# First batch dense around the routed blocks, routed rows added into the output by the transfer

## The chip, the cores and the metric

The kernel runs on one core of a Trainium2 chip. A core has five engines with queues of their own: PE (TensorE, matrix products and transposes), DVE (VectorE), ACT (ScalarE), POOL (GpSimd) and SP (SyncE, which here only issues transfers), and 16 DMA engines. The engines wait for each other by semaphores alone; every one works its own instructions in program order. The metric is the time of one execution on the device in microseconds, as the median of several runs.

## The reference, cut to what matters

A cross-attention layer and behind it a mixture of experts, on x of 4 batches x 256 rows x 128, all in float32:

```
x = x + xattn(layernorm(x), ctx, mask)            # 16 heads of 8, 64 keys a batch
n = layernorm(x)
p = softmax(n @ Wg + bg)                          # 8 experts
top_idx = top_k(p, 2);  s = p * one_hot(top_idx);  s = s / (s.sum() + 1e-8)
h = gelu(n @ W1[e] + b1[e])                       # 128 -> 512, for each expert e
x = x + sum over e of (h @ W2[e] + b2[e]) * s[e]  # 512 -> 128
```

Only two of the eight experts count for a row, so a kernel may either work out all experts for a row (dense) or send the row to its two experts (routed).

## The kernel before, in words

The rows are held as 8 tiles of 128; a batch is two tiles. **Attention** goes batch by batch; behind it come the residual (`residual`, x1), the second norm (`second_norm`, x2n, its reciprocal root on POOL in `second_rstd`), the turn of the normed rows on PE (`turn_x2`), the gate products (`gates`), and on DVE the two largest gates (`choose`), which PE and DVE turn into places (`ranks`, `places`): the row of a list, sorted by expert, to which each normed row goes.

Three batches (RB = 3, 0 to 2) are **routed**. POOL sends each of their rows twice (`send`, L486), with an indirect transfer for each tile and choice, so 12 in all, into the DRAM tensor x_slots, where each expert has its stretch. A row carries its own number behind its 128 values (ROW = 132). When all twelve have landed, SP loads the first 256 rows of each expert (8 blocks, L361), and five further blocks whose expert comes out of a table of counts (DYN, L365); their weights are copied by POOL (`dynamic_weights`, L513). So there are 13 routed blocks of 256 rows (NB). The last batch is **dense**: all 8 experts for its 256 rows, 8 blocks.

The FFN works through these 21 blocks in an order written out by hand: `STEPS` (L69), first LEAD = 3 dense blocks, then the 13 routed ones, then the 5 other dense ones. Each step has two half-steps j; in each, PE makes 256 hidden columns (`up`), four half-steps ahead (RING = 4), ACT works Gelu on them (`gelu`) and casts the high half (`hid_high`), DVE subtracts for the low half (`hid_low`), and PE multiplies by the second weights (`down`), with three products for one, since a float32 is split in two parts. Behind a step come the bias on DVE (`bias_y`), the turn on PE (`turn_y`) and `take_y`, which stands two steps behind: for a dense block it adds the weighted rows into x1, for a routed one it copies them to one of four y_rows buffers. A routed block's rows are turned on PE (`turn_slots`) and split on DVE (`split_x`) three steps ahead of their use.

For each routed block, POOL sends the y_rows by two indirect transfers into the DRAM tensor y_slots (L526), at the row's number for its first or second choice; nothing waits between these but for a free buffer. When all 26 have landed, SP reads y_slots back in two loads (L369, L370), POOL weights the first choice's rows with the gate shares, adds them to x1, weights the second choice's and adds those (L533 to L541), and SP stores the result. The dense batch is stored last (L375). The weights' splitting in two parts (`split_weights`, L472) also runs on POOL: experts 0 to 4 during attention, 5 to 7 behind the sends. The gate shares of all rows are worked out once, with Exp on ACT between the attention's last step and the first Gelu (L644) and five small operations on DVE in the FFN's first steps (`shares`, L915).

## Time and profile before

| | |
|---|---|
| time of the runs | 168.86 us median of 3 (167.44 to 169.74) |
| time of the profiled execution | 169.31 us, its span 167.4 us |
| PE busy | 133.9 us, 80% of the span |
| DVE / ACT / POOL busy | 121.7 / 90.8 / 100.8 us |
| DMA | 19.15 MB, 114 GB/s mean |

The profile is of one execution on the chip. "Busy" is the time in which an engine works an instruction; a wait counts as idle. The chain of waits follows the end of the execution back: at each step to what released it. A timeline lists an engine's instructions in order of time, with the idle time before them in brackets and what ended it. A transfer's landing is counted from its issue. "Span" is first to last instruction; the time of a run includes what lies around it.

### The profile page before, as it was taken

How to read it: one execution, taken by the hardware profiler on the slowest of the kernel's cores; microseconds unless marked ns; L12 is line 12 of the kernel's file. 1: busy time of each engine (PE TensorE's matmuls, PEld its weight loads, DVE VectorE, ACT ScalarE, POOL GpSimd, SP SyncE). 2: the span in 40 equal slices, each digit the busy share in tenths (PEclk: the TensorE clock that was granted, in tenths of full speed). 3: DMA queues.
4: the chain of work that ended last, by engine and by line, in shares of the span. 5: the costliest groups of instructions: out<-in, count | busy, mean ns of one | idle time of the engine just before them, and what ended most of it. 6: DMA issues, size and time to landing. Idle time of an engine off the chain costs nothing.

```text
span 167.4 us, 2694 instructions
## 1 busy us (share of the span) xinstructions
PE 133.9 (80%) x835; PEld 114.8 (69%) x835; DVE 121.7 (73%) x302; ACT 90.8 (54%) x204; POOL 100.8 (60%) x131
## 2 busy tenths in 40 slices
PE   4859649997878893669995798999999999998500
PEld 3634438665756772548994797999999999998400
DVE  5698885849799989744379589888768886777600
ACT  3138728484653521104966077667777778888000
POOL 7874989999082273657996420256446565660590
PEclk9999956999999998555699699999999999999975
DMA  4505999995000010001474899401000000004104
GB/s 138 121 16 105 258 339 333 343 338 180 2 0 0 0 36 32 32 32 48 105 176 97 298 419 417 184 28 39 27 28 25 28 25 4 0 2 136 56 0 127
DMA packets 19273, 19.15 MB, mean 114 GB/s; under 512 B 1953, under 2 KB 17100, under 8 KB 18618
## 3 DMA queue, kind: packets, MB, share of 16 engines
q1 hardware_dynamic: 16834, 11.57, 24.2%
q0 software_dynamic: 2048, 7.24, 12.3%
q10 hardware_dynamic: 376, 0.16, 0.3%
q8 instruction: 7, 0.11, 0.3%
q14 instruction: 8, 0.07, 0.1%
HBM read 7.82 MB, written 6.42 MB: 85 GB/s over the span
## 4 chain that ended last, share of the span: by engine, by line
PE 48%; DVE 24%; POOL 10%; issue 6%; DMA 4%; ACT 4%; POOLq 1%; DVEq 0%
PE bank L1238 16%; PE bank L1252 14%; PE bank L1025 4%; DVE sumT L770 4%; DVE nmax L754 3%; PE bank L1076 3%; DMA xnT<-y_slots 3%; POOL x_slots L492 2%; DVE x_mem L693 2%; DVE k_blk L960 2%; PE bank L1036 2%; DVE nm_cols L763 2%; PE bank L1219 2%; PE bank L1207 2%; PE bank L1061 1%
## 5 line engine op out<-in xcount | busy, mean ns | idle before, releaser
L526 POOL DMA_INDIRECT y_slots<-y_rows,probs_mem x26 | 25.6, 983 | 26.0 <-DVE y_rows L947 21.4
L960 DVE TENSOR_TENSOR k_blk<-bank,k_blk 128x512 fp32r<-128x512 f32 x42 | 28.7, 684 | 8.0 <-ACT k_blk L659 8.0
L654 ACT ACTIVATE bank<-bank,bias_cols 128x256 f32<-128x256 f32 x64 | 25.9, 446 | 15.5 <-PE bank L1238 15.1
L1252 PE MATMUL bank<-k_blk,w_hl 128*128 128x256 f32 x192 | 30.5, 297 | 4.2 <-DVE k_blk L960 3.9
L1252 PEld LDWEIGHTS bank<-k_blk,w_hl 128*128 128x128 f32 x192 | 25.6, 196 | 6.7 <-issue 5.5
L659 ACT CAST k_blk<-bank 128x512 fp32r<-128x512 f32 x42 | 25.1, 601 | 0.0
L479 POOL TENSOR_TENSOR w_hl<-w_raw,w_hl 128x512 fp32r<-128x512 f32 x16 | 20.0, 1272 | 0.0
L1238 PE MATMUL bank<-x_hi,w_hl 128*128 128x256 f32 x64 | 16.7, 328 | 0.0
L492 POOL DMA_INDIRECT x_slots<-x2n,place x12 | 11.8, 987 | 7.3 <-DVE place L826 4.4
L1076 PE MATMUL bank<-probs_mem,v_blk 128*128 128x256 f32 x64 | 15.5, 383 | 0.1
L1238 PE MATMUL bank<-xT_hi,w_hl 128*128 128x256 f32 x64 | 15.2, 300 | 0.0
L1076 PEld LDWEIGHTS bank<-probs_mem,v_blk 128*128 128x128 f32 x64 | 11.6, 190 | 2.4 <-issue 1.3
L754 DVE TENSOR_REDUCE nmax<-bank 128x8 f32<-128x512 f32 x16 | 10.5, 685 | 3.6 <-PE bank L1036 3.6
L1238 PEld LDWEIGHTS bank<-x_hi,w_hl 128*128 128x128 f32 x64 | 12.7, 223 | 0.0
L931 DVE CAST xT_hi<-bank 128x256 fp32r<-128x256 f32 x13 | 5.5, 423 | 9.2 <-PE bank L1207 9.2
L582 ACT CAST q_st<-bank 32x256 fp32r<-32x256 f32 x16 | 5.8, 362 | 10.8 <-PE bank L1047 10.5
L1238 PEld LDWEIGHTS bank<-xT_hi,w_hl 128*128 128x128 f32 x64 | 11.5, 198 | 0.0
L589 ACT ACTIVATE probs_mem<-bank 128x512 f32<-128x512 f32 x16 | 8.9, 598 | 3.8 <-PE bank L1061 3.5
L654 ACT ACTIVATE bank<-bank,bias_dyn 128x256 f32<-128x256 f32 x20 | 8.1, 444 | 4.2 <-PE bank L1238 4.2
L1238 PE MATMUL bank<-x_lo,w_hl 128*128 128x256 f32 x32 | 10.0, 314 | 0.0
L476 POOL TENSOR_SCALAR w_hl<-w_raw 128x512 fp32r<-128x512 f32 x16 | 9.6, 617 | 0.2
L1036 PE MATMUL bank<-k_blk,q_st 97*128 97x256 f32 x32 | 7.8, 333 | 2.4 <-ACT k_blk L611 1.3
(176 smaller groups left out, 304.8 us busy)
## 6 DMA issues: line engine op xcount, KB each, us to landing
w_raw<-in_L_ffn_W SPq DMA_DIRECT2D x16, 256.0 KB, 5.8
x_slots<-blank SPq DMA_DIRECT2D x1, 3300.0 KB, 16.1
q_st<-w_hl POOLq DMA_DIRECT2D x2, 1024.0 KB, 5.6
w_dyn<-w_hl POOLq DMA_DIRECT2D x2, 1024.0 KB, 7.7
probs_mem<-x_slots SPq DMA_DIRECT2D x13, 132.0 KB, 2.4
w_last<-w_hl POOLq DMA_DIRECT2D x1, 1024.0 KB, 8.9
x_mem<-in_x SPq DMA_DIRECT2D x2, 256.0 KB, 4.1
y_slots<-y_rows,probs_mem POOLq DMA_INDIRECT x26, 2.2
```

The costliest lines, as they stand in the source:

```text
L476: pool.tensor_scalar(w_hl[:, e, 0, c], w_raw[:, e, 1, c], 1.0, 1.0, ALU.mult, ALU.mult).then_inc(whi_ready[e], 1)
L479: pool.tensor_tensor(w_hl[:, e, 1, c], w_raw[:, e, 1, c], w_hl[:, e, 0, c].bitcast(F32), ALU.subtract).then_inc(wlo_ready[e], 1)
L492: pool.indirect_dma_start(x_slots[0:ENT * BS], bass.IndirectOffsetOnAxis(ap=place[:, t, k:k + 1], axis=0), x2n[:, t, k, :], None).then_inc ...
L526: pool.indirect_dma_start(y_slots[:], bass.IndirectOffsetOnAxis(ap=x_in[:, n, s, P:P + 1].bitcast(U32), axis=0), y_rows[:, n % 4, s, :], N ...
L654: act.activation(bank[j % RING][:, cols], bank[j % RING][:, cols], ACT.Gelu_apprx_tanh, bias=b1_of(st, c0 + k)).then_inc(gelu_done, 1)
L659: act.copy(hid_hi[:, j % RING, :], bank[j % RING][:]).then_inc(hid_split, 1)
L754: dve.tensor_reduce(nmax[:, TB * b + t, 8 * half:8 * half + 8], bank[half][:].rearrange("p (a k) -> p a k", k=SK), AX.X, ALU.max, negate=T ...
L960: dve.tensor_tensor(hid_lo[:, j % RING, :], bank[j % RING][:], hid_hi[:, j % RING, :].bitcast(F32), ALU.subtract).then_inc(lo_ready, 1)
L1036: ins = pe.matmul(bank[half][:, gg * 256:(gg + 1) * 256], q_st[0:EXT + 1, g, t * P:(t + 1) * P], k_blk[0:EXT + 1, g, b, :, :].rearrange("p ...
L1076: ins = pe.matmul(bank[4 + b % 2][:, gg * S:(gg + 1) * S], v_blk[:, b, pair * P:(pair + 1) * P], probsT[:, b % 2, pair, :], start=(pair % ...
L1238: ins = pe.matmul(bank[j % RING][:, k * BS:(k + 1) * BS], weights_of(st, a)[:, w], x, start=(m == 0), stop=(m == 2))
L1252: ins = pe.matmul(bank[5 - st % 2][:, 0:BS], weights_of(st, a)[:, w], h[:, j % RING, k * BS:(k + 1) * BS], start=(c0 + k == 0 and m == 0), ...
```

## The change

The dense batch is now batch 0, whose normed rows are ready first, and batches 1 to 3 are routed. Seven dense blocks stand ahead of the routed ones (LEAD = 7), the eighth behind. The first products stand directly behind the attention loop on PE, and what is left of routing for batches 1 to 3 (`ranks`, `turn_x2`, `gates`, `project(3)`, the table) is put between the half-steps of the first steps. All weights are split on POOL ahead of the sends, their low halves in pieces of 256 columns.

The routed rows carry their gates along: `attach` (POOL) writes a row's chosen gate value and its eight sorted ones behind the row's number (ROW = 140). When the slots are loaded, DVE takes differences for all 26 half blocks (`row_differences`), ACT works Exp on them (`row_exps`), and DVE makes the shares (`row_shares`).

There is no y_slots any more. SP stores x1 of the routed batches into the output; POOL multiplies each block's y_rows by the rows' shares and adds them into the output with two indirect transfers that add (compute_op). Since two blocks can hold the same output row, the adds of a block wait until both of the block before have landed (`y_added`).

```diff
-    ROW = P + 4
+    ROW = P + 2 + E + 2
-    LEAD = 3
+    LEAD = 7
...
@@ sync
+            for b in range(1, B):
+                t = slice(TB * b, TB * (b + 1))
+                sp.wait_ge(x1_ready, b + 1)
+                sp.dma_start(out_t[:, t, :], x1[:, t, :]).then_inc(x1_sent, 16)
             sp.wait_ge(sent, 16 * TOP * RT)
...
-            for r in range(4):
-                sp.wait_ge(y_sent[r], 32 * len(range(r, NB, 4)))
-            sp.dma_start(y_first, y_slots[0:CAP].rearrange("(t p) d -> p t d", p=P)).then_inc(ld_first, 16)
-            sp.dma_start(y_second, y_slots[CAP:2 * CAP].rearrange("(t p) d -> p t d", p=P)).then_inc(ld_second, 16)
-            for h in range(2):
-                sp.wait_ge(out_ready, h + 1)
-                sp.dma_start(out_t[:, RT // 2 * h:RT // 2 * (h + 1), :], y_out[:, RT // 2 * h:RT // 2 * (h + 1), :]).then_inc(stored, 16)
             sp.wait_ge(y_summed, TB * E)
-            sp.dma_start(out_t[:, RT:T, :], x1[:, RT:T, :]).then_inc(stored_last, 16)
-            sp.wait_ge(stored, 32)
+            sp.dma_start(out_t[:, 0:TB, :], x1[:, 0:TB, :]).then_inc(stored_last, 16)
+            sp.wait_ge(y_added, 32 * NB)
...
@@ gpsimd
-                for k, c in enumerate((slice(0, HID), slice(HID, HID + CW))):
-                    pool.wait_ge(whi_ready[e], k + 1)
+                for k in range((HID + CW) // BS):
+                    c = slice(k * BS, (k + 1) * BS)
+                    pool.wait_ge(whi_ready[e], k * BS // HID + 1)
...
+            def attach(b):
+
+                t = slice(TB * b, TB * (b + 1))
+                pool.wait_ge(cand_ready, b + 1)
+                link(pool.tensor_scalar(x2n[:, routed(b), :, P + 1], cand[:, t, 1, 0:TOP], 1.0, 1.0, ALU.mult, ALU.mult))
+                link(pool.tensor_scalar(x2n[:, routed(b), :, P + 2:P + 2 + E], cand[:, t, 1, :].unsqueeze(2).to_broadcast([P, TB, TOP, E]),
+                                        1.0, 1.0, ALU.mult, ALU.mult))
...
-            for e in range(1, 4):
+            for e in range(1, 5):
                 split_weights(e)
             second_rstd(0)
-            split_weights(4)
+            split_weights(5)
+            split_weights(6)
             second_rstd(1)
+            split_weights(7)
+            second_rstd(2)
             pool.wait_ge(ids_ready, 1)
             pool.wait_ge(blanked, 16)
-            send(0)
-            second_rstd(2)
-            send(1)
+            attach(1)
+            send(1, range(1))
             second_rstd(3)
+            send(1, range(1, TB))
+            attach(2)
             send(2)
-            for e in range(5, E):
-                split_weights(e)
+            attach(3)
+            send(3)
...
             for n in range(NB):
                 pool.wait_ge(y_copied, n + 1)
+                if n == 0:
+                    pool.wait_ge(row_share, 1)
+                link(pool.tensor_tensor(y_rows[:, n % 4, :, :], y_rows[:, n % 4, :, :],
+                                        row_gate[:, 2 * n:2 * n + 2, 0:1].to_broadcast([P, 2, D]), ALU.mult))
+                if n:
+                    pool.wait_ge(y_added, 32 * n)
+                else:
+                    pool.wait_ge(x1_sent, 16 * RB)
                 for s in range(2):
-                    pool.indirect_dma_start(y_slots[:], bass.IndirectOffsetOnAxis(ap=x_in[:, n, s, P:P + 1].bitcast(U32), axis=0),
-                                            y_rows[:, n % 4, s, :], None, bounds_check=TOP * CAP - 1, oob_is_err=False).then_inc(y_sent[n % 4], 16)
...
+                    pool.indirect_dma_start(out_rows, bass.IndirectOffsetOnAxis(ap=x_in[:, n, s, P:P + 1].bitcast(U32), axis=0),
+                                            y_rows[:, n % 4, s, :], None, bounds_check=T * P - 1, oob_is_err=False,
+                                            compute_op=ALU.add).then_inc(y_added, 16)
...
@@ scalar
+            def row_exps():
+
+                act.wait_ge(row_less, 1)
+                act.activation(row_gate[:], row_gate[:], ACT.Exp).then_inc(row_exp_done, 1)
+
             for j in range(UNITS):
                 gelu(j)
+                if j == 0:
+                    x2T_of(2)
+                if j == 4:
+                    x2T_of(3)
                 if j >= 1:
                     hid_high(j - 1)
+                if j == 2 * LEAD + 5:
+                    row_exps()
...
@@ vector
             choose(1)
+            second_norm(2)
             normed_values(3)
             places(1)
-            second_norm(2)
+            choose(2)
             residual(3)
-            choose(2)
...
+            def row_differences():
+
+                for n in range(NB):
+                    dve.wait_ge(ld_slots[n], 16)
+                dve.tensor_tensor(row_gate[:], rows_in[:, :, P + 1:P + 2 + E], rows_in[:, :, P + 2:P + 3].to_broadcast([P, 2 * NB, 1 + E]),
+                                  ALU.subtract).then_inc(row_less, 1)
+
+            def row_shares():
+
+                dve.wait_ge(row_exp_done, 1)
+                count(dve.tensor_reduce(row_sum[:], row_gate[:, :, 1:1 + E], AX.X, ALU.add))
+                link(dve.tensor_tensor(row_norm[:], row_gate[:, :, 1], row_gate[:, :, 2], ALU.add))
+                link(dve.scalar_tensor_tensor(out=row_norm[:], in0=row_sum[:], scalar=1e-8, in1=row_norm[:], op0=ALU.mult, op1=ALU.add))
+                link(dve.reciprocal(row_norm[:], row_norm[:]))
+                dve.tensor_tensor(row_gate[:, :, 0], row_gate[:, :, 0], row_norm[:], ALU.mult).then_inc(row_share, 1)
...
+                    if j == 2 * LEAD + 4:
+                        row_differences()
+                    if j == 2 * LEAD + 6:
+                        row_shares()
...
@@ tensor
             up(0)
-            table_count()
-            for j in range(1, RING):
-                up(j)
+            up(1)
+            ranks(1)
+            turn_x2(2)
+            up(2)
+            gates(2)
+            up(3)
+            project(3)
```

Where instructions stand now. First POOL behind the attention's last norms (rstd is the second norm's reciprocal root; x_slots<-x2n are the sends; w_hl<-w_raw the weights' splitting). Before, the last two batches' sends and what follows them:

```order
L492 DMA x_slots<-x2n,place 6144x132 x4
L407 TENSOR_SCALAR rstd<-mv 128x2
L408 TENSOR_TENSOR rstd<-rstd,minus_half 128x2
L492 DMA x_slots<-x2n,place 6144x132 x4
L476 TENSOR_SCALAR w_hl<-w_raw 128x512 x2
L479 TENSOR_TENSOR w_hl<-w_raw,w_hl 128x512 x2
```

Now, from the last root ahead of the sends (batch 2's) to the second batch's sends:

```order
L408 TENSOR_TENSOR rstd<-rstd,minus_half 128x2
L491 TENSOR_SCALAR x2n<-cand 128x4
L492 TENSOR_SCALAR x2n<-cand 128x4x8
L501 DMA x_slots<-x2n,place 6144x140 x2
L407 TENSOR_SCALAR rstd<-mv 128x2
L408 TENSOR_TENSOR rstd<-rstd,minus_half 128x2
L501 DMA x_slots<-x2n,place 6144x140 x2
L491 TENSOR_SCALAR x2n<-cand 128x4
L492 TENSOR_SCALAR x2n<-cand 128x4x8
L501 DMA x_slots<-x2n,place 6144x140 x4
```

The splitting has moved ahead of the sends, the first batch's sends stand around batch 3's root, and two small operations stand ahead of each batch's sends.

Second, POOL's last part. Before (w_last is the last copied weights; out_y in the other piece is the kernel's output):

```order
L517 DMA w_last<-w_hl 128x2048
L526 DMA y_slots<-y_rows,probs_mem 1536x128 x26
L533 TENSOR_TENSOR xnT<-xnT,share 128x768
L536 TENSOR_TENSOR x<-x,xnT 128x768
L533 TENSOR_TENSOR x_mem<-x_mem,share 128x768
L541 TENSOR_TENSOR x_mem<-x,x_mem 128x384 x2
```

Now, the copy of the last weights and the first two of 13 blocks, which all look alike:

```order
L530 DMA w_last<-w_hl 128x2048
L540 TENSOR_TENSOR y_rows<-y_rows,row_gate 128x256
L547 DMA out_y<-y_rows,probs_mem 1024x128 x2
L540 TENSOR_TENSOR y_rows<-y_rows,row_gate 128x256
L547 DMA out_y<-y_rows,probs_mem 1024x128 x2
```

The four groups of products and sums behind the transfers are gone; in their place a product stands ahead of each pair of transfers.

Third, DVE in the step ahead of the first routed copy; k_blk is the hidden part's low half, y_sb the bias step, y_rows the routed copy, xT_hi and xT_lo the split of a slot:

```order
L990 TENSOR_TENSOR row_gate<-probs_mem 128x234
L981 TENSOR_TENSOR k_blk<-bank,k_blk 128x512
L968 COPY y_rows<-bank 128x256
L952 CAST xT_hi<-bank 128x256
L954 TENSOR_TENSOR xT_lo<-bank,xT_hi 128x256
L981 TENSOR_TENSOR k_blk<-bank,k_blk 128x512
L960 TENSOR_SCALAR y_sb<-bank,bias_cols 128x256
L996 TENSOR_REDUCE row_sum<-row_gate 128x26
L997 TENSOR_TENSOR row_norm<-row_gate 128x26
L998 SCALAR_TENSOR_TENSOR row_norm<-row_sum,row_norm 128x26
L999 RECIPROCAL row_norm<-row_norm 128x26
L1000 TENSOR_TENSOR row_gate<-row_gate,row_norm 128x26
```

The rows of row_gate, row_sum and row_norm are new; between the first of them and the sum lies ACT's one Exp, which ACT works behind the cast of the half-step before. In the kernel before the like stood once, for all rows, in the FFN's first steps.

## Rows read from the trace of the kernel before

**Rows 1.** Chain of waits, its end: start us, duration us, what.

```profile
147.00 0.42 DVE y_rows L947
149.46 2.09 DMA y_slots<-y_rows,probs_mem
151.57 4.87 DMA xnT<-y_slots
```

**Rows 2.** Timeline of SP's queue: start, duration us, engine, line, operation, out<-in, count.

```profile
80.98 3.98 SPq L361 DMA_DIRECT2D probs_mem<-x_slots  x8
...
163.94 0.49 SPq L375 DMA_DIRECT2D out_y<-x  x1
```

**Rows 3.** Timeline of POOL around the sends; in brackets idle before, and its releaser.

```profile
67.67 1.04 POOL L492 DMA_INDIRECT x_slots<-x2n,place  x1 [3.11 <-DVE place L826]
...
72.56 0.19 POOL L407 TENSOR_SCALAR rstd<-mv 128x2 f32<-128x2 f32 x1
72.84 0.72 POOL L408 TENSOR_TENSOR rstd<-rstd,minus_half 128x2 f32<-128x2 f32 x1
...
77.41 0.95 POOL L492 DMA_INDIRECT x_slots<-x2n,place  x1 [0.30 <-issue]
78.67 0.96 POOL L492 DMA_INDIRECT x_slots<-x2n,place  x1 [0.30 <-issue]
```

**Rows 4.** Timeline of POOL, last block's transfer into y_slots.

```profile
148.18 0.98 POOL L526 DMA_INDIRECT y_slots<-y_rows,probs_mem  x1 [0.80 <-DVE y_rows L947]
```

**Rows 5.** Transfers by issue: out<-in, queue, count, us to landing.

```profile
probs_mem<-x_slots SPq DMA_DIRECT2D x13, 132.0 KB, 2.4
...
y_slots<-y_rows,probs_mem POOLq DMA_INDIRECT x26, 2.2
...
out_y<-x_mem SPq DMA_DIRECT2D x2, 192.0 KB, 2.1
x_slots<-x2n,place POOLq DMA_INDIRECT x12, 2.3
```

**Rows 6.** DMA packets from 107 to 136 us, then from 136 to 151.6.

```profile
DMA packets 516, 0.84 MB, mean 29 GB/s; under 512 B 303, under 2 KB 306, under 8 KB 512
...
DMA packets 322, 0.03 MB, mean 2 GB/s; under 512 B 320, under 2 KB 320, under 8 KB 320
```

**Rows 7.** Timeline of DVE: batch 1's places, first routed copies.

```profile
67.20 0.19 DVE L826 TENSOR_REDUCE place<-place_of 128x4 uint32<-128x32 f32 x1
...
106.71 0.42 DVE L947 COPY y_rows<-bank 128x256 f32<-128x256 f32 x1
107.87 0.42 DVE L931 CAST xT_hi<-bank 128x256 fp32r<-128x256 f32 x1 [0.74 <-PE bank L1207]
...
108.67 0.68 DVE L960 TENSOR_TENSOR k_blk<-bank,k_blk 128x512 fp32r<-128x512 f32 x1
...
110.26 0.41 DVE L947 COPY y_rows<-bank 128x256 f32<-128x256 f32 x1
```

**Rows 8.** Timeline of ACT: table load at the FFN's start, one half-step.

```profile
78.08 1.28 ACT L654 ACT_TABLE_LOAD   x1
...
106.62 0.60 ACT L659 CAST k_blk<-bank 128x512 fp32r<-128x512 f32 x1
107.65 0.81 ACT L654 ACTIVATE bank<-bank,bias_cols 128x256 f32<-128x256 f32 x2 [0.43 <-PE bank L1238]
```

**Rows 9.** Timeline of PE: first slot's turn, longest stall, last turn.

```profile
84.33 0.38 PE L1207 MATMUL bank<-ident,probs_mem 128*128 128x128 f32 x2
...
93.14 1.19 PE L1252 MATMUL bank<-k_blk,w_hl 128*128 128x256 f32 x4 [2.94 <-DVE k_blk L960]
...
157.86 0.41 PE L1219 MATMUL bank<-ident,y_sb 128*128 128x128 f32 x2 [0.97 <-DVE x L953]
```

**Rows 10.** Groups of POOL by form: line, operation, shapes, count | busy us, mean ns.

```profile
L479 POOL TENSOR_TENSOR w_hl<-w_raw,w_hl 128x512 fp32r<-128x512 f32 x16 | 20.0, 1272 | 0.0
...
L533 POOL TENSOR_TENSOR xnT<-xnT,share 128x768 f32<-128x768 f32 x1 | 1.5, 1465 | 6.1 <-DMA xnT<-y_slots 6.1
```

205 lines of the change are left out of this document (108 added, 97 removed).

## The prediction

> **What bounds the kernel now.** I read the chain of waits from its end first. It names what the last 20 us wait for, and that isn't TensorE: the last routed rows are copied out at 147.0, POOL's transfer of them into y_slots lands at 149.46 + 2.09 = 151.55, and SP reads y_slots back (4.87 us) [rows 1]; behind it POOL weights and adds, and SP's timeline has the last store's issue at 163.94 [rows 2]; a store lands after 2.1 us [rows 5], so the span's end at 167.4 lies 1.4 us behind a last landing. Then POOL's timeline, around the sends of the normed rows into x_slots [rows 3] and around the transfers into y_slots [rows 4], since both stand in the change's path; then the transfers' own times [rows 5]; then DVE, ACT and PE for the distance from "routed rows loaded" to "routed rows computed" [rows 7 to 9].
>
> **What is taken away.** From 151.55 to the end are 15.9 us; all but the 1.4 us of the ending, so 14.5 us, go: the read-back, four POOL steps and the stores behind them. Against that I set what the new order puts between the sends and the last add. The FFN starts earlier (first products behind the attention instead of behind the last batch's routing), but that helps only if the routed rows, not PE, don't decide the end. So the sum goes along the routed rows.
>
> **Step 1: the sends.** Batches 1 to 3 are routed instead of 0 to 2, so all twelve sends now stand behind the first routed batch's places. In the kernel before, the places that released the second four were done at 67.20 + 0.19 = 67.39 [rows 7]; they were batch 1's, as the first four are now. The norm of batch 2 stands ahead of them now, and weight splits run on POOL in that stretch; I take 68.3, and 68.6 for the first send (0.28 us later, as 67.67 behind 67.39 [rows 3]). Eleven distances of 1.26 us (77.41 to 78.67 [rows 3]) are 13.9. In between lie one reciprocal root (0.19 and 0.72 with gaps, about 1.1 [rows 3]) and a wait of about 0.5 for batch 3's statistics, and two attach steps of two small operations, 0.5 us each by the 0.19 of that first step: the last send starts at 68.6 + 13.9 + 1.1 + 0.5 + 1.0 = 85.1. It lands 2.3 later [rows 5], at 87.4; before, 78.67 + 2.3 was SP's first slot load at 80.98 [rows 2, 3]. That load lands 2.4 later [rows 5]: the first slot is turned at 90.0, against 84.33 [rows 9]. PE, with seven dense blocks in hand, comes to this turn in the fifth; whether it is there a little before or after doesn't matter. Four of the twelve sends hid under the attention before; that is what is lost here.
>
> **Step 2: to the first routed rows.** The turn of slot 0 stands ten half-steps ahead of the first y_rows copy in both kernels (three steps ahead of use, two behind). Before, 84.33 to 106.71 + 0.42 = 107.13 [rows 7, 9], 22.8 us, with a PE stall of 2.94 behind the gate shares in it [rows 9], whose operations now stand earlier: 19.9.
>
> **Step 3: the gates of the rows.** They are now worked out per slot, with an Exp on ACT between two Gelus, in the half-step ahead of the first copy. The kernel before changes ACT's table between Exp and Gelu for 1.28 us [rows 8]. Now there are two such loads more; I take it that the first doesn't wait for the Exp's input. Undisturbed, from the end of a hidden cast to the end of the y_rows copy of the next half-step are 106.62 + 0.60 = 107.22 to 110.26 + 0.41 = 110.67, 3.45 us [rows 7, 8]. Now: 1.45 until DVE begins the low half (107.22 to 108.67), 1.0 for it and the bias (108.67 to 110.26 without the second low half's 0.6), 0.4 for the differences, 0.45 for the Exp (as long as half a Gelu pair of 0.81), 1.28 for the load back (the first load hides under DVE's 2.9), a pair of Gelus 0.81, cast 0.60, low half 0.6, copy 0.41: 7.0 us, so some 3.6 more. PE has no other work in that time: everything of its ring behind it waits for the same ACT. First copy: 90.0 + 19.9 + 3.6 = 113.5. The shares stand one low half ahead of the next copy. From copy to copy DVE takes 107.13 to 110.26, 3.1, with 0.74 of waiting for PE's turn [rows 7], which is there already now; without that and the low half, and with five small operations of about 0.2 and their gaps (1.2; the places take 0.19 [rows 7]), they come 3.0 later, at 116.5. POOL's product of 128x256 has no row; 1465 ns for 768 columns with a broadcast and 1272 for 512 without [rows 10] bound it between 0.49 and 0.64: 0.55, and with the waits around it the first add starts 1.2 later, at 117.7.
>
> **Step 4: the adds, one block after the other.** This is the term that decides. The transfers into y_slots never waited for each other; now the first of a block's two waits until both of the block before have landed. A cycle is: from the landing to the first issue, 1.28 from first to second issue (148.18 to 149.46 [rows 1, 4]), and from the second issue to its landing. For the first piece the bounds are 0.28 (sends behind a compute step [rows 3]) and 0.80 (behind a y_rows copy, with a DMA just ended on POOL [rows 4]); ahead of the new wait stands a product, as ahead of the sends a root, so 0.35. For the landing, a plain transfer of this kind gives 2.1 below (the last takes 2.09 [rows 1]) and, if the rows of out were first read and only then written, 2.1 + 2.4 = 4.5 above, with a slot load as the reading [rows 5]; it is nearest to the plain one, whose issue and landing it shares, so 2.6. The five last blocks hardly carry rows: up to 136 us sixteen transfers moved 0.84 MB, behind it ten moved 0.03 [rows 6]; they get 2.2. So eight cycles of 4.2 and four of 3.8: 48.8 us, where PE delivers twelve blocks in 147.0 - 106.7 = 40.3 [rows 1, 7]. The last block's first add starts at 166.5, its second lands at 166.5 + 1.28 + 2.2 = 170.0, end of the span 171.4.
>
> The adds are one case of a page's rule. The Trainium skill ("Collectives: The Full Stack", section "The bandwidth ceiling: the fold count and why AG ≠ RS ≠ AR") says that a transfer that adds reads two sources for each piece, and so moves about half as fast. By "DMA: Bandwidth & Descriptors", section "Anatomy of one DMA — SWDGE (gpsimd) path", some 2.0 us of a transfer are fixed; with 64 KB over 436 GB/s behind them, 0.15 us more, the two pages together would make the landing an estimated 2.3, and the sum 2.4 us less than mine. The trace agrees with the fixed part (2.1 to 2.3 for all these transfers [rows 5]); of an add it shows nothing.
>
> **Elsewhere.** The split's low half in 256 columns instead of 512 costs POOL starts and lies under the attention's waits; the blank fill of x_slots grows by 8 columns in 132 and is needed 30 us later; three stores of x1 go out from SP's queue ahead of the slot loads while SP waits for the sends, each issued in about 0.5 [rows 2]. The eighth dense block and its store end far ahead of the adds: 147.0 to PE's last turn at 157.86 [rows 1, 9] was 10.9 us for five dense blocks, now it is one, behind a last routed copy at 113.5 + 40.3 = 153.8.
>
> **Sum.** 171.4 of span; the profiled execution took 169.31 for 167.4, 1.9 around it, and lies 0.45 above the median of 168.86: 171.4 + 1.9 - 0.45 = 172.9, **173.0 us**.
>
> **Rivals.** *The adds land like plain transfers.* Cycle 0.28 + 1.28 + 2.1 = 3.66, twelve 43.9, end 117.7 + 43.9 + 1.28 + 2.1 + 1.4 = 166.4, time 167.9: no change. For it speaks that 2.1 is nearly all fixed; against it the additional read. *The adds are much slower.* A landing of 3.2 or more costs 8 x 0.6 = 4.8 us: from 178 us on; with 4.5 and 0.80 the cycle is 6.6 and the sum 173.0 + 8 x 2.4 + 4 x 0.45 = 194. For it: the issue on POOL (0.98 us) may also grow, which counts twice in a cycle. *The adds keep up with PE* (the other sign). If a cycle is no longer than PE's block of 40.3 / 12 = 3.36, PE paces the end: 117.7 + 40.3 + 1.28 + 2.1 + 1.4 = 162.8, time 164.2. It decides from a cycle of 3.45 down (165.5 us). For it: POOL's product and its wait may lie wholly under the landing; against it: 1.28 and 2.1 alone are 3.38.
>
> **How the numbers follow.** 2% is about what a measurement of this kernel can tell from no change: below 165.5 faster, above 172.2 slower. My forecast, adds at 3.8 to 4.2 a block with the first at about 117.7, gets 0.46 (own range 169 to 177; 0.26 of it above 172.2, 0.20 within). Plain landings 0.16 (no change); much slower adds 0.16 (slower); adds that keep up 0.22 (faster). So faster 0.22, no change 0.36, slower 0.42. The range of 164 to 182 leaves out about half of the last case and the upper part of the third.
>
> **What would show it.** In the changed kernel: the first slot's turn near 90; two table loads on ACT with PE idle some 4 us around 106 to 112; POOL's first add near 118; from there a distance of about 4 us between the blocks' first issues, POOL waiting for a landing and not for y_rows; PE done 10 us and more before the end. I am wrong if POOL waits for y_rows in that stretch (the adds keep up), if the sends end much earlier than 87, or if the distance is 5 us.

## The result, and the profile after

The changed kernel takes 205.44 us, the median of 4 runs (204.96 to 206.67), against 168.58 us for the kernel before on the same chip (167.44 to 169.74): 1.220 times as long, with a 95% interval of 1.209 to 1.230. The forecast was 173.0 us with a range to 182. The profiled execution's span is 204.8 us, where the forecast had 171.4; the 33.4 us between are what has to be explained.

| | before | forecast of after | after |
|---|---|---|---|
| span of the profiled execution, us | 167.4 | 171.4 | 204.8 |
| first send behind the first routed batch's places | 67.67 | 68.6 | 76.46 |
| first slot turned on PE | 84.33 | 90.0 | 98.08 |
| first transfer of routed rows made (after: the first add) | | 117.7 | 127.10 |
| from there to the last block's first transfer, twelve blocks | | 48.8 | 70.3 |
| from there to the end | | 4.9 | 7.4 |

The three lower rows carry the miss: 9.4 us until the first add, 21.5 in the chain of adds, 2.5 behind it; together 33.4.

The chain of waits has changed its owner. Of before, PE held 48% of the chain; of after, DMA holds 21% and POOL 19% (share of the span by engine, from part 4 of the page). "issue" is time in which the engine waited for nothing that the profile shows; SPq, POOLq and DVEq are work of an engine's instruction queue. First the row of before, then the two of after:

```profile
PE 48%; DVE 24%; POOL 10%; issue 6%; DMA 4%; ACT 4%; POOLq 1%; DVEq 0%
```

```profile
DMA 21%; POOL 19%; issue 16%; PE 15%; DVE 14%; SPq 8%; ACT 3%; POOLq 2%; DVEq 0%
DMA out_y<-y_rows,probs_mem 18%; POOL out_y L547 10%; POOL x_slots L501 5%; PE bank L1083 4%; PE bank L1134 4%; SPq L368 3%; DVE nmax L772 3%; SPq L371 3%; DVE nm_cols L781 2%; SPq L372 2%; DMA probs_mem<-x_slots 2%; DVE sumT L788 2%; DVE x_mem L711 2%; PE bank L1094 1%; PE bank L1119 1%
```

The chain's rows from the last send on (start, us, what):

```profile
93.40 2.28 DMA x_slots<-x2n,place
...
127.10 1.70 POOL out_y L547
129.10 3.13 DMA out_y<-y_rows,probs_mem
133.06 1.57 POOL out_y L547
134.94 3.17 DMA out_y<-y_rows,probs_mem
138.94 1.57 POOL out_y L547
...
193.88 2.71 DMA out_y<-y_rows,probs_mem
197.41 1.58 POOL out_y L547
198.99 1.87 POOLq L74
```

From 127.10 on there is nothing on the chain but POOL making an adding transfer, that transfer landing and some 0.8 us until POOL makes the next, block after block. It answers [rows 1], where one transfer, one read-back and POOL's sum made the end. One cycle in detail, on POOL's timeline (start, us; in brackets the idle time before, and its releaser):

```profile
133.06 1.57 POOL L547 DMA_INDIRECT out_y<-y_rows,probs_mem  x1 [1.73 <-DMA out_y<-y_rows,probs_mem]
134.94 1.56 POOL L547 DMA_INDIRECT out_y<-y_rows,probs_mem  x1 [0.30 <-issue]
135.96 1.19 POOL L540 TENSOR_TENSOR y_rows<-y_rows,row_gate 128x256 f32<-128x256 f32 x1
138.94 1.57 POOL L547 DMA_INDIRECT out_y<-y_rows,probs_mem  x1 [1.79 <-DMA out_y<-y_rows,probs_mem]
...
191.99 1.58 POOL L547 DMA_INDIRECT out_y<-y_rows,probs_mem  x1 [1.34 <-DMA out_y<-y_rows,probs_mem]
...
197.41 1.58 POOL L547 DMA_INDIRECT out_y<-y_rows,probs_mem  x1 [1.32 <-DMA out_y<-y_rows,probs_mem]
199.30 1.56 POOL L547 DMA_INDIRECT out_y<-y_rows,probs_mem  x1 [0.30 <-issue]
```

With rows, first issue to second issue takes 134.94 - 133.06 = 1.88 us, the second's landing 3.17 us (the chain's row), and from the landing, 138.11, to the next first issue 0.83: 5.88 in all. A block without rows takes 197.41 - 191.99 = 5.42, its landing being 2.71. Making one such transfer takes POOL 1.56 us where a plain one took 0.98 [rows 4]. POOL's product (1.19 us) lies under the landing and costs nothing there.

Ahead of the chain, four places answer to [rows 2] and [rows 7 to 9]. SP's slot loads, DVE's differences of the rows, ACT's Exp between two table loads, and PE's turn of slot 0 and its stall, all of after (timelines, one engine each):

```profile
95.69 7.21 SPq L368 DMA_DIRECT2D probs_mem<-x_slots  x8
104.56 9.51 SPq L372 DMA_DIRECT2D probs_mem<-x_slots  x5
```

```profile
117.84 0.40 DVE L990 TENSOR_TENSOR row_gate<-probs_mem 128x234 f32<-128x234 f32 x1 [2.48 <-DMA probs_mem<-x_slots]
121.96 0.41 DVE L968 COPY y_rows<-bank 128x256 f32<-128x256 f32 x1
```

```profile
112.93 1.28 ACT L671 ACT_TABLE_LOAD   x1
118.28 0.40 ACT L671 ACTIVATE row_gate<-row_gate 128x234 f32<-128x234 f32 x1 [4.07 <-DVE row_gate L990]
118.69 1.28 ACT L661 ACT_TABLE_LOAD   x1
```

```profile
98.08 0.44 PE L1257 MATMUL bank<-ident,probs_mem 128*128 128x128 f32 x2 [0.20 <-DMA probs_mem<-x_slots]
122.09 1.65 PE L1304 MATMUL bank<-k_blk,w_hl 128*128 128x256 f32 x6 [5.10 <-DVE k_blk L981]
```

The eight loads of static slots take SP 7.21 us to issue instead of 3.98 [rows 2], the five others 9.51; DVE waits 2.48 us for the last of them, and PE idles 5.10 us ahead of the first routed copy at 121.96. TensorE's granted clock is 0.82 of full speed on the mean against 0.90; the page shows it at 0.5 (1.2 of 2.4 GHz) in the last seven of forty slices, from 169 us on, when PE has waited for the chain of adds for most of the time.

### The profile page after: what moved, and what is told of

Read it like the earlier page. It is cut to its first block, busy times and chain, and to the rows that moved or that the text cites. A ratio compares the mean times of both kernels' runs of the same rounds, so it can differ in the third digit from the quotient of the medians.

```text
span 204.8 us, 2753 instructions
## 1 busy us (share of the span) xinstructions
PE 139.8 (68%) x835; PEld 119.7 (58%) x835; DVE 122.3 (60%) x307; ACT 93.5 (46%) x206; POOL 121.6 (59%) x161
## 3 DMA queue, kind: packets, MB, share of 16 engines
q1 hardware_dynamic: 15282, 11.09, 18.8%
## 4 chain that ended last, share of the span: by engine, by line
DMA 21%; POOL 19%; issue 16%; PE 15%; DVE 14%; SPq 8%; ACT 3%; POOLq 2%; DVEq 0%
DMA out_y<-y_rows,probs_mem 18%; POOL out_y L547 10%; POOL x_slots L501 5%; PE bank L1083 4%; PE bank L1134 4%; SPq L368 3%; DVE nmax L772 3%; SPq L371 3%; DVE nm_cols L781 2%; SPq L372 2%; DMA probs_mem<-x_slots 2%; DVE sumT L788 2%; DVE x_mem L711 2%; PE bank L1094 1%; PE bank L1119 1%
## 5 line engine op out<-in xcount | busy, mean ns | idle before, releaser
L547 POOL DMA_INDIRECT out_y<-y_rows,probs_mem x26 | 40.9, 1574 | 25.9 <-DMA out_y<-y_rows,probs_mem 17.8
L1304 PE MATMUL bank<-k_blk,w_hl 128*128 128x256 f32 x192 | 33.2, 315 | 7.5 <-DVE k_blk L981 7.3
L661 ACT ACTIVATE bank<-bank,bias_cols 128x256 f32<-128x256 f32 x64 | 26.2, 449 | 20.7 <-PE bank L1288 20.6
L1304 PEld LDWEIGHTS bank<-k_blk,w_hl 128*128 128x128 f32 x192 | 27.8, 211 | 10.1 <-DVE k_blk L981 6.6
L540 POOL TENSOR_TENSOR y_rows<-y_rows,row_gate 128x256 f32<-128x256 f32 x13 | 15.0, 1152 | 22.7 <-DVE row_gate L1000 22.7
L480 POOL TENSOR_TENSOR w_hl<-w_raw,w_hl 128x256 fp32r<-128x256 f32 x32 | 22.3, 732 | 0.0
L1269 PE MATMUL bank<-ident,y_sb 128*128 128x128 f32 x42 | 9.2, 305 | 15.6 <-issue 15.6
L968 DVE COPY y_rows<-bank 128x256 f32<-128x256 f32 x13 | 5.4, 417 | 22.5 <-DMA out_y<-y_rows,probs_mem 22.5
L1134 PE MATMUL bank<-probs_mem,v_blk 128*128 128x256 f32 x64 | 18.1, 429 | 0.1
L1134 PEld LDWEIGHTS bank<-probs_mem,v_blk 128*128 128x128 f32 x64 | 13.4, 219 | 3.3 <-issue 1.6
L1269 PEld LDWEIGHTS bank<-ident,y_sb 128*128 128x128 f32 x42 | 5.2, 152 | 16.9 <-issue 16.9
L590 ACT CAST q_st<-bank 32x256 fp32r<-32x256 f32 x16 | 5.8, 363 | 13.3 <-PE bank L1105 13.0
```

What stands on the lines that cost most here:

```text
L480: pool.tensor_tensor(w_hl[:, e, 1, c], w_raw[:, e, 1, c], w_hl[:, e, 0, c].bitcast(F32), ALU.subtract).then_inc(wlo_ready[e], 1)
L540: link(pool.tensor_tensor(y_rows[:, n % 4, :, :], y_rows[:, n % 4, :, :], row_gate[:, 2 * n:2 * n + 2, 0:1].to_broadcast([P, 2, D]), ALU.m ...
L547: pool.indirect_dma_start(out_rows, bass.IndirectOffsetOnAxis(ap=x_in[:, n, s, P:P + 1].bitcast(U32), axis=0), y_rows[:, n % 4, s, :], Non ...
L661: act.activation(bank[j % RING][:, cols], bank[j % RING][:, cols], ACT.Gelu_apprx_tanh, bias=b1_of(st, c0 + k)).then_inc(gelu_done, 1)
L1134: ins = pe.matmul(bank[4 + b % 2][:, gg * S:(gg + 1) * S], v_blk[:, b, pair * P:(pair + 1) * P], probsT[:, b % 2, pair, :], start=(pair % ...
L1269: ins = pe.transpose(bank[7][:, at:at + P], y_sb[:, st % 2, k * P:(k + 1) * P], ident[:])
```

## The experiments

Times stand beside the kernel before on the same chip, whose median was 168.5 to 168.9 us. Spans and places in time are those of one profiled execution of each kernel. That of after was the longest of its four (span 204.8; the others 203.1 to 203.9), so gains read from spans come out one to two us larger than those of the medians; where that matters, both are given.

### Four versions of the routed rows' way out

The change does two things to a routed block's transfer: it adds, and it waits for the block before. Three kernels complete the square. The first keeps the waits and drops the adding:

```diff
-                                            y_rows[:, n % 4, s, :], None, bounds_check=T * P - 1, oob_is_err=False,
-                                            compute_op=ALU.add).then_inc(y_added, 16)
+                                            y_rows[:, n % 4, s, :], None, bounds_check=T * P - 1, oob_is_err=False).then_inc(y_added, 16)
```

> The changed kernel, with the rows of each block written over the output's rows instead of added to them, and every wait kept (left out: the adding, so the routed part replaces the residual and the later of two blocks wins). Theory A, the adding transfer itself is dear: POOL falls back from 1.57 us to about 0.98 us for making one transfer and the landing from 3.15 to about 2.2 us, so a cycle is 0.77 + 1.28 + 2.2 = 4.25 us with data and about 3.9 us without, 12 cycles take 49 us instead of 70.3, and the time falls from 205.4 to about 183 us. Rival B, the wait for a landing is dear whatever the transfer does: cycles stay at 5.4 to 5.9 us and the time stays above 200 us.

187.55 us (ratio to before 1.121, interval 1.087 to 1.154), span 185.9. POOL's timeline (first issues of two neighbouring blocks) and its group of these transfers (count | busy us, mean ns | idle before, releasers):

```profile
131.23 1.00 POOL L547 DMA_INDIRECT out_y<-y_rows,probs_mem  x1 [1.41 <-DMA out_y<-y_rows,probs_mem]
132.54 0.97 POOL L547 DMA_INDIRECT out_y<-y_rows,probs_mem  x1 [0.31 <-issue]
135.61 1.00 POOL L547 DMA_INDIRECT out_y<-y_rows,probs_mem  x1 [1.44 <-DMA out_y<-y_rows,probs_mem]
```

```profile
L547 POOL DMA_INDIRECT out_y<-y_rows,probs_mem x26 | 25.8, 990 | 22.5 <-DMA out_y<-y_rows,probs_mem 16.0 <-issue 5.6 <-POOL y_rows L540 0.9
```

A cycle is 4.38 us (4.24 without rows), an issue takes 990 ns instead of 1574 and lands after 2.2 us. Twelve cycles take 52.9 us instead of 70.3. Theory A stands: with every wait in place, the adding alone costs 17.4 us of the chain and 18.9 of the span (17.9 by the medians). The forecast cycle of 4.25 was 0.13 short, that of 3.9 without rows 0.34, and the time 4.6 us above the expected 183.

The second adds without waiting. Each routed row has a row of its own in a table:

```diff
-            pool.iota(x2n[:, :, :, P:ROW].bitcast(I32), pattern=[[P, RT], [0, TOP], [0, ROW - P]], base=TB * P,
+            pool.iota(x2n[:, :, :, P:ROW].bitcast(I32), pattern=[[P, RT], [CAP, TOP], [0, ROW - P]], base=0,
...
-                if n:
-                    pool.wait_ge(y_added, 32 * n)
...
-                    pool.indirect_dma_start(out_rows, ...
+                    pool.indirect_dma_start(y_slots[:], ...
```

> The changed kernel, with the rows added into a table of their own that has one row for each routed row, so no block waits for the block before (left out: the routed part of the output; the table is read by nobody). Theory A: POOL itself is then the bound, with 1.88 us from the first adding transfer to the second and about 3.1 us back to the next block's first, 4.95 us a block against 3.54 us at which TensorE turns blocks; the time is about 195 us. Rival B, the wait is the whole price: the blocks follow TensorE at 3.54 us and the time is about 173 us.

194.13 us (1.160, 1.121 to 1.199), span 191.5. The same two views:

```profile
130.77 1.57 POOL L548 DMA_INDIRECT y_slots<-y_rows,probs_mem  x1 [0.76 <-POOL y_rows L543]
132.65 1.56 POOL L548 DMA_INDIRECT y_slots<-y_rows,probs_mem  x1 [0.30 <-issue]
133.66 1.20 POOL L543 TENSOR_TENSOR y_rows<-y_rows,row_gate 128x256 f32<-128x256 f32 x1
135.62 1.57 POOL L548 DMA_INDIRECT y_slots<-y_rows,probs_mem  x1 [0.76 <-POOL y_rows L543]
```

```profile
L548 POOL DMA_INDIRECT y_slots<-y_rows,probs_mem x26 | 40.9, 1573 | 13.9 <-POOL y_rows L543 10.0 <-issue 4.0
L543 POOL TENSOR_TENSOR y_rows<-y_rows,row_gate 128x256 f32<-128x256 f32 x13 | 15.0, 1153 | 23.6 <-DVE row_gate L1001 23.6
```

POOL waits for no landing, and yet a block takes 4.85 us: 1.88 between the issues, 1.56 for the second, 0.65 until the product is done and 0.76 of waiting behind it. The product's rows are 1153 ns on the mean, but they begin half a us ahead of the end of the transfer's row (133.66 against 132.65 + 1.56 = 134.21), so only 0.65 of them is added time. POOL itself is slower than PE's 3.54 us a block (in after, before the adds hold DVE up, the y_rows copies stand at 130.49, 134.03 and 137.57). Taking the waits away and keeping the adding wins 13.3 us of span and leaves the kernel 24 us slower than before.

The third is the second with plain transfers, neither adding nor waiting:

```diff
-                                            y_rows[:, n % 4, s, :], None, bounds_check=TOP * CAP - 1, oob_is_err=False,
-                                            compute_op=ALU.add).then_inc(y_sent[n % 4], 16)
+                                            y_rows[:, n % 4, s, :], None, bounds_check=TOP * CAP - 1, oob_is_err=False).then_inc(y_sent[n % 4], 16)
```

> The changed kernel, with plain transfers into a table with one row for each routed row, no waits between blocks (left out: the adding, and so the routed part of the output). It is the changed order with neither the adding nor its waits. Both theories expect that the blocks follow TensorE at about 3.54 us, the thirteenth block is copied out near 165 us, the last dense block ends near 169 us and the time is about 172 us; above 180 us would say that the order itself, not the adds, carries most of the loss.

180.13 us (1.076, 1.044 to 1.108), span 178.0. Both theories had 172, and both missed for one reason, seen on POOL:

```profile
170.44 0.63 POOL L543 TENSOR_TENSOR y_rows<-y_rows,row_gate 128x256 f32<-128x256 f32 x1
171.84 1.00 POOL L548 DMA_INDIRECT y_slots<-y_rows,probs_mem  x1 [0.77 <-POOL y_rows L543]
173.14 0.97 POOL L548 DMA_INDIRECT y_slots<-y_rows,probs_mem  x1 [0.30 <-issue]
```

```profile
L543 POOL TENSOR_TENSOR y_rows<-y_rows,row_gate 128x256 f32<-128x256 f32 x13 | 8.2, 632 | 23.9 <-DVE row_gate L1000 23.7
```

POOL's two transfers (1.30 from one to the next, 0.97 for the second), its product (632 ns) and 0.77 of waiting behind it are 3.71 us a block, more than PE's 3.54, and the first transfer stands at 127.27: 127.27 + 12 x 3.71 = 171.8. I had let the blocks follow PE.

So the square, in us of the profiled spans (before 167.4):

| | plain | adding |
|---|---|---|
| no wait between blocks | 178.0 | 191.5 |
| each block waits for the one before | 185.9 | 204.8 |

The two costs don't simply add up. By the chains alone (first transfer of the first block to that of the thirteenth), which leave out the scatter of the start, the four are 44.6 and 58.4 us without waits, 52.9 and 70.3 with them: the adding costs 13.8 us without the waits and 17.4 with them. Making an adding transfer takes POOL 0.58 us more, and a block pays that twice. Without waits POOL itself is the bound, and twice 0.58 is as much as the whole difference of a block (4.85 - 3.71 = 1.14). With waits the second making lies inside the landing, which is counted from the issue: without rows twice 0.58 is again as much as the whole difference of a cycle (5.42 - 4.24 = 1.18), and with rows 0.3 us more are left for the landing itself (5.88 - 4.38 = 1.50). And 10.6 of the 37.4 us of span are there with neither.

### The five blocks without rows

```diff
-            sp.wait_ge(y_added, 32 * NB)
+            sp.wait_ge(y_added, 32 * E)
...
-            for n in range(NB):
+            for n in range(E):
                 pool.wait_ge(y_copied, n + 1)
...
-                        dve.wait_ge(y_added, 32 * (n - 3))
+                        dve.wait_ge(y_added, 32 * min(n - 3, E))
```

> The changed kernel without the adding transfers of the last five blocks, which hold no rows with these inputs. Theory A (each block costs one cycle in the chain, with rows or without): the eighth block's add lands at about 175 us as in the changed kernel, TensorE then has its last two or three blocks to do, and the time is about 186 us, some 19 us less. Rival C (transfers that move nothing are nearly free, the chain is paid by the eight blocks with rows): the time stays within 5 us of 205 us.

180.67 us (1.079, 1.047 to 1.112), span 178.6: 26.2 us less (24.8 by the medians), nearly five cycles of 5.42. DVE's last row:

```profile
175.66 0.61 DVE L974 SCALAR_TENSOR_TENSOR x<-bank,sel,x 128x128 f32<-128x128 f32 x2 [0.80 <-PE bank L1269]
```

The last add is made at 170.03 and lands 3.2 later; the end is now the last dense block, finished on DVE at 175.66 + 0.61 and stored from 176.30. Theory A stands; 186 was too high because PE was further on than I had it. A transfer whose rows are all out of bounds costs its issue and its landing, 2.7 us, like any other.

### The sends: what made attention late

Attention itself ends later in the changed kernel. On DVE's timeline the first operation that is itself over a microsecond longer in after than in before is a cast of 32 columns, which takes 4.80 us instead of 1.73. The rows are the cast of after, POOL beside it, and the cast of before:

```profile
41.54 4.80 DVE L781 CAST nm_cols<-nmax 128x32 fp32r<-128x32 f32 x1
```

```profile
39.60 2.80 POOL L480 TENSOR_TENSOR w_hl<-w_raw,w_hl 128x256 fp32r<-128x256 f32 x4
42.36 1.21 POOL L476 TENSOR_SCALAR w_hl<-w_raw 128x512 fp32r<-128x512 f32 x2
43.52 2.78 POOL L480 TENSOR_TENSOR w_hl<-w_raw,w_hl 128x256 fp32r<-128x256 f32 x4
```

```profile
40.01 1.73 DVE L763 CAST nm_cols<-nmax 128x32 fp32r<-128x32 f32 x1
```

The cast ends at 46.34, and POOL's last row ends at 46.30. In the kernel before, POOL's third split ended at 39.21 + 2.48 = 41.69 with nothing behind it, and the cast at 41.74. The change puts the split of expert 4 behind the one of expert 3, ahead of second_rstd(0), without a gap.

```diff
-            for e in range(1, 5):
+            for e in range(1, 4):
                 split_weights(e)
             second_rstd(0)
+            split_weights(4)
             split_weights(5)
-            split_weights(6)
             second_rstd(1)
-            split_weights(7)
+            split_weights(6)
             second_rstd(2)
+            split_weights(7)
```

> The changed kernel with the weight splits on POOL one place later: expert 4 behind the first block's rstd as in the kernel before, 5 with it, 6 behind the second rstd, 7 behind the third. Theory D (the cast of the row maxima on VectorE, 4.80 us at 41.54 us instead of 1.73 us, is held by POOL's fifth split beside it, and the later VectorE work of attention is shifted by it): the cast takes under 2 us, the first send to the slots starts near 71 us instead of 76.5 us, and the time falls by 4 to 6 us, to about 200 us. Rival E (attention is late because TensorE got a lower clock between 20 and 55 us, 0.74 to 0.78 instead of 0.83 to 1.0): the first send stays within 1.5 us of 76.5 us and the time within 1.5 us.

202.84 us (1.204, 1.188 to 1.220), span 200.1: 2.6 us less by the medians, where 4 to 6 were expected, and 4.7 by the spans. The cast and the first send:

```profile
40.34 1.81 DVE L782 CAST nm_cols<-nmax 128x32 fp32r<-128x32 f32 x1
```

```profile
71.86 1.11 POOL L501 DMA_INDIRECT x_slots<-x2n,place  x1 [3.56 <-issue]
```

The cast is back at 1.81 us and the first send is at 71.86 instead of 76.46. Theory D stands for the place, with less of the time than expected. How much is the cast's own, seven other kernels here show that keep the changed order of the splits: in them the cast lasts 4.46 to 6.12 us, begins between 40.12 and 42.16 and ends each time 0.03 to 0.05 us behind POOL's train of splits, and their first send stands at 75.05 to 76.30. So the held cast is worth 3.2 to 4.6 us of the 7.9 by which the first send missed its forecast; the 3.3 left at 71.86 no run here separates (DVE's order has the norm of batch 2 and the low half of the dense batch ahead of the places now).

Rival E's lower clock is no part of it. In the changed kernel the granted clock is 0.74 from 20 to 40 us and 0.77 from 40 to 55; in split_later it is 0.83 and 0.89, but so it is in the seven other kernels, whose first send is late all the same. The cast begins only at 41.54, so it can't have lowered the clock ahead of that either; why it was lower in that one execution no run shows.

### The slot loads: what stood beside them

```diff
+            for i in range(DYN):
+                pool.wait_ge(ld_slots[E + i], 16)
             for i in range(DYN):
                 dynamic_weights(i)
```

> The changed kernel with the five weight copies on POOL held until the five dynamic slot loads have landed. Theory F (the slot loads are slow because the weight copies move 5 MB beside them): eight static loads are issued in about 4 us and five dynamic ones in about 5 us instead of 7.2 and 9.5 us, they land in about 2.4 us instead of 8.9, VectorE's differences of the rows run near 115 us instead of 117.84 us without a wait for a load, the first add starts 3 to 5 us earlier, and the time falls by as much, to about 201 us. Rival G (the dynamic loads are late because the table that names them is late, and row gates stand behind other work): the first add moves by less than 1 us.

202.90 us (1.204, 1.190 to 1.218), span 200.5. SP's timeline:

```profile
95.33 3.97 SPq L368 DMA_DIRECT2D probs_mem<-x_slots  x8
100.33 5.03 SPq L372 DMA_DIRECT2D probs_mem<-x_slots  x5
```

Issue times are back at 3.97 and 5.03 us (7.21 and 9.51), DVE makes the differences at 114.88 without waiting for a load, and the first add stands at 124.03, 3.1 us earlier. Theory F stands. The span is 4.3 us shorter (2.5 by the medians); 1.2 of that are in the chain, which takes 69.1 us here: the changed kernel's one cycle of 7.38 us (144.69 to 152.07, with a landing of 4.35) is 5.93 here. Why that one was long I can't say; plain_wait has a long one too, of 5.27 us from 144.48 on, so it isn't the adding.

### The row gates

```diff
-                if j == 2 * LEAD + 5:
-                    row_exps()
...
-                dve.wait_ge(row_exp_done, 1)
+                dve.wait_ge(row_less, 1)
```

> The changed kernel without the exponential of the rows' score differences on ScalarE (left out: that exponential, so the routed shares are wrong; the sums on VectorE stay). Theory H (the row gates stand in the way of ScalarE: table load 1.28, wait 4.07, Exp 0.40, table load 1.28 us, and TensorE idles 5.10 us for it): ScalarE's Gelus go on, TensorE's stall before 122.09 us falls to 2 us or less, the first add starts about 4 us earlier, near 123 us, and the time falls by about 4 us to 201 us. Rival: VectorE itself is held by the wait for the last slot load (2.48 us), so the first add moves by less than 1.5 us.

202.17 us (1.202, 1.191 to 1.214), span 200.5. PE's longest idle time between 102 and 126 us:

```profile
123.59 0.98 PE L1302 MATMUL bank<-k_blk,w_hl 128*128 128x256 f32 x6 [0.21 <-DVE k_blk L979]
```

It falls from 5.10 to 0.21 us, and the first add stands at 124.58, 2.5 earlier where about 4 were expected, although slot 0 is turned 2.3 later than in the changed kernel (100.39; PE waited 3.72 us for that load). Theory H stands for its place. What it costs can be read beside weights_after_slots, mended and skip_five, which keep the Exp and in which DVE waits for no slot load either: from the turn of slot 0 to the first add they take 26.3, 26.3 and 27.0 us, and this kernel 124.58 - 100.39 = 24.2. So the Exp costs 2.1 to 2.8 us of the first add. The last of the three is the nearest, since there too PE waited for slot 0 (3.75 us, until 99.64).

### Both mends together

The two edits above, that of the splits and that of the weight copies, in one kernel.

> The changed kernel with both mends together: the weight splits on POOL one place later, and the weight copies held until the dynamic slot loads have landed. If the two causes are separate and the chain of adds behind them is a fixed length, the gains add up: first add 7 to 8 us earlier than 127.10 us, near 119.5 us, the chain of 12 cycles as long as before (about 70 us), span about 196 us and time about 197 us. If both mends removed the same delay, the span stays near 200 us.

198.28 us (1.179, 1.168 to 1.191), the span 196.0 as expected, and 7.2 us less than the changed kernel by the medians. The first add stands at 120.39, 6.7 us earlier than 127.10, the chain takes 68.3. Apart the two mends gave 4.5 and 3.1 on the first add, so they are nearly separate. And even so mended, the changed kernel is 18% slower than before: the chain of adds is left.

### The order alone, with the ending of the kernel before

The changed order and the row weights, but plain transfers into y_slots, read back and summed on POOL as before:

```diff
+            pool.wait_ge(x1_ready, B)
+            pool.wait_ge(ld_first, 32)
+            link(pool.tensor_tensor(x1[:, TB:T, :], x1[:, TB:T, :], y_first, ALU.add))
+            pool.wait_ge(ld_second, 32)
+            for h in range(2):
+                t = slice(RT // 2 * h, RT // 2 * (h + 1))
+                pool.tensor_tensor(y_out[:, t, :], x1[:, TB + RT // 2 * h:TB + RT // 2 * (h + 1), :], y_second[:, t, :], ALU.add).then_inc(out_ready, 1)
```

> The first half of the change alone: the changed order (first batch dense, seven blocks ahead, row weights on POOL), but the ending of the kernel before: plain transfers into a table, read back and added up on POOL. Nothing is left out. Theory I (the dense blocks behind the routed ones had hidden the landing, the read-back and the sum; with one left they are bare): last transfer made at 174.1 us, landed at 176.3, read back by 181.2, added by 185, stored 3.9 us later: span near 189 us, time near 190 us. Rival J (the order by itself is about neutral and all of the loss comes from the adding): within 3 per cent of the kernel before, under 174 us.

189.47 us (1.127, 1.114 to 1.140), span 188.7. The stores on SP, and POOL's last transfer and its first sum:

```profile
183.81 1.33 SPq L384 DMA_DIRECT2D out_y<-x_mem  x2
```

```profile
173.78 0.97 POOL L552 DMA_INDIRECT y_slots<-y_rows,probs_mem  x1 [0.30 <-issue]
180.92 1.79 POOL L557 TENSOR_TENSOR x<-x,xnT 128x768 f32<-128x768 f32 x1 [6.17 <-DMA x_mem<-y_slots]
```

Theory I stands: last transfer issued at 173.78, both tables read back from 175.91 on and there at 180.92, stores issued from 183.81. The five dense blocks behind the routed ones in the kernel before had hidden most of that ending [rows 1, 9]; with one left it is bare. So the first half of the change alone costs 21 us, about half of it by the bare ending (span 188.7 against 178.0 of plain_nowait, which has the same order and no such ending). The second half, the adding, was to save that ending and costs another 16.

### Two costs that the kernel before has too

The runs point at two costs that the kernel before has too. Its ending is POOL's sum, 6.9 us behind the read-back, while DVE is done with its dense blocks at 158.9. So DVE takes three of the six tiles:

```diff
+            dve.wait_ge(ld_first, 16)
+            for t in range(RT // 2):
+                ins = dve.scalar_tensor_tensor(out=x1[:, t, :], in0=y_first[:, t, :], scalar=share[:, t, 0:1], in1=x1[:, t, :],
+                                               op0=ALU.mult, op1=ALU.add)
...
+            dve.wait_ge(ld_second, 16)
+            for t in range(RT // 2):
+                dve.scalar_tensor_tensor(out=y_out[:, t, :], in0=y_second[:, t, :], scalar=share[:, t, 1:2], in1=x1[:, t, :],
+                                         op0=ALU.mult, op1=ALU.add).then_inc(out_half, 1)
```

> The kernel before, with the last weighted sum shared: the first three tiles of the routed batches on VectorE (a fused multiply and add of a tile takes 0.30 us there), the other three on POOL, which did all six in 6.9 us from 156.58 us. Nothing is left out. Expected: POOL's half ends near 160.4 us, VectorE's, behind its last dense block at 158.9 us, near 160.7 us, so the last store of routed rows starts 2.5 to 3 us earlier and the time falls to about 165.5 us. Rival: VectorE and POOL slow each other on the same memory, the halves end after 162.5 us and the time is within 1 us of 168.5 us.

166.89 us, ratio 0.989 (0.984 to 0.994): 2.0 us less of the 3 expected, clear of the noise but only 1.1%, less than the 2% from which a version is called faster here. POOL's half ends at 158.88 + 0.99 = 159.87, earlier than expected, DVE's at 161.19, later. Its rows say why:

```profile
158.43 1.84 DVE L981 SCALAR_TENSOR_TENSOR x<-xnT,share,x 128x128 f32<-128x128 f32 x3
160.31 0.88 DVE L988 SCALAR_TENSOR_TENSOR x_mem<-x_mem,share,x 128x128 f32<-128x128 f32 x3
```

Three tiles took 1.84 us while POOL ran beside them and 0.88 behind POOL's last operation.

The other is the cast on DVE that POOL holds, 1.73 us in the kernel before. The splits of experts 3 and 4 wait until DVE has made the maxima:

```diff
-            for e in range(1, 4):
+            for e in range(1, 3):
                 split_weights(e)
+            pool.wait_ge(nm_ready, 3)
+            split_weights(3)
             second_rstd(0)
+            pool.wait_ge(nm_ready, 4)
             split_weights(4)
```

> The kernel before, with POOL's splits of expert 3 and expert 4 held until VectorE has made the row maxima of the third and of the fourth block, so that no split runs beside those casts. Nothing is left out. Theory D carried over (a split on POOL holds a cast or a scaling on VectorE beside it): the casts of 1.73 us at 40.01 and of 1.20 us at 50.25 us fall to about 0.2 us and the scaling of 1.33 us at 47.70 us to 0.60 us, attention ends up to 3.3 us earlier, and the time falls by 1.5 to 3 us from 168.7 us. Rival: the casts are slow for another reason, or the work behind them waits for TensorE anyway: the time stays within 0.7 us.

166.21 us, ratio 0.981 (0.973 to 0.990), so below 1 but not surely by 2%. The two casts:

```profile
41.25 0.18 DVE L766 CAST nm_cols<-nmax 128x32 fp32r<-128x32 f32 x1
49.22 0.18 DVE L766 CAST nm_cols<-nmax 128x32 fp32r<-128x32 f32 x1
```

0.18 us each. The reciprocal root behind the second batch's statistics stands at 55.38 instead of 57.31, and the time falls by 2.4 us.

> The kernel before with two edits: the splits of experts 3 and 4 held as in splits_gated, and the last weighted sum shared between VectorE and POOL as in sum_shared. Nothing is left out. The two lie at opposite ends of the kernel, so their gains should add up: 2.0 us of sum_shared and 1.5 to 3 us of the held splits, a time of about 164 us. If the earlier end of attention only lengthens a wait behind it, the time is that of sum_shared, about 166.9 us.

164.05 us, ratio 0.972 (0.964 to 0.979), span 161.7: the gains add up (4.6 us against 2.0 + 2.4), and this version is faster than both kernels, with its whole interval beyond 2%. It keeps the order and the transfers of the kernel before.

## Why the prediction was wrong

**What bounds the kernel.** Right: the end went along the routed rows, POOL waits for landings and not for y_rows, and PE is done early (its last dense block's store is issued at 182.24, 22 us ahead of the end).

**Step 1, the sends: 7.9 us short.** The forecast let the norm of batch 2 and the weight splits cost 0.9 us together, and under "Elsewhere" it priced the splits at nothing, hidden under attention's waits. It named the cover but looked only at POOL, where the gap was real. The price fell on the other engine: the cast on DVE was held by POOL's train of splits. Putting the splits back gave 4.6 us (3.2 to 4.6 beside the other kernels that keep them there); the other 3.3 stay open. The distances of the twelve sends and the landing behind them were right: from first send to first slot load 95.69 - 76.46 = 19.2, forecast 18.8.

**Steps 2 and 3, to the first add: right in their sum (1.3 us more), by luck.** From the turn of slot 0 to the end of the first copy 122.37 - 98.08 = 24.3 us, forecast 19.9 + 3.6 = 23.5. Without the Exp it took 19.1 (no_row_exp), forecast 19.9; with the Exp and no wait for a slot load 21.7 to 22.2 (weights_after_slots, mended, skip_five), forecast 23.5. So both terms were somewhat too dear, and a term that the sum didn't have made up for it: DVE's wait for the last slot load (2.48 us), behind weight copies that move at the same time. In the kernel before the copies started at 92.36, when the last of the slot loads was being issued.

**Step 4, the add chain: the step that failed.** The mechanism was as forecast: a cycle of restart, two issues and a landing, twelve times, and no other work on the path. All three of its terms were mis-sized:

| us | forecast | after, blocks with rows | after, blocks without |
|---|---|---|---|
| from landing to first issue | 0.35 | 0.83 | 0.82 |
| first issue to second | 1.28 | 1.88 | 1.89 |
| second issue to landing | 2.6, empty 2.2 | 3.17 | 2.71 |
| cycle | 4.23, empty 3.83 | 5.88 | 5.42 |

Of some 1.6 us a cycle a third each is the restart, the issue and the landing. For the issue the sum took the plain transfer's 1.28 without a bound above it, though the rival of much slower adds says that it may grow, and counts twice; a new operation's issue is a term with a range like its landing. For the landing I chose near the plain one, "whose issue and landing it shares"; it shares neither: it is 1.0 us longer than the plain one, and 0.6 of that is the longer making over again. For the restart I took a send behind a compute step, while the other bound, the row behind a transfer (0.80 [rows 4]), was the size of it. Since a cycle is paid twelve times, some 1.6 us in three pieces became 19.6 of the 21.5; 1.5 more are the one long cycle. The sign of being wrong that the prediction had named, a distance of 5 us between the blocks, is what came. The range ended at 182, with the much slower adds at 194 inside that rival and outside the range. That rival's chain, 48.8 + 21.0 = 69.8 us, comes near the measured 70.3 by luck, since it has a landing of 4.5 and the plain issue; the measured time lies 11 us above even its end, since the 9.4 us from ahead of the chain and the 2.5 behind it stood in no rival.

**The sum's form.** The ending of 4.9 was 7.4: issue 1.88, landing 2.7, and 2.8 behind the landing instead of 1.4; what fills those 2.8 no run here tells.

**The rivals.** "Much slower adds" was the one that came, and the sentence that speaks for it, the issue on POOL growing, was most of its cause: counted twice it is 1.2 of the 1.5 us between a plain and an adding cycle with rows, and all of the 1.2 without. Plain landings were measured too: with them the kernel would have taken 187.6 us, not 167.9. "Keeps up with PE" was out of reach on any landing, since POOL alone needs 3.71 us a block with plain transfers and 4.85 with adding ones.

**The page's rule.** By the Trainium skill ("Collectives: The Full Stack", section "The bandwidth ceiling: the fold count and why AG ≠ RS ≠ AR", and "DMA: Bandwidth & Descriptors", section "Anatomy of one DMA — SWDGE (gpsimd) path") the landing came to an estimated 2.3 us. The traces give 2.1 to 2.2 for the plain transfers of this kernel and 3.2 for the adding ones with the same rows; with no rows at all the adding ones still take 2.7, the plain ones 2.1. So 0.6 of the 1.0 us of difference isn't in the bytes, which are all that the rule speaks of; it is as long as POOL's longer making, 1.56 against 0.97.

## What to carry over

A wait from transfer to transfer on one queue turns every term of the transfer, its issue on the engine too, into a serial cost, once for each block; count the blocks first, empty ones among them, and bound each term from above. An ending that other work hides is cheap however long it looks, so ask what will stand behind it after the change before paying to remove it. When work moves on one engine into another engine's busy stretch, price it on both.
